# A two-layer attention kernel: spread rows, waits by head group, shared PSUM banks, a re-planned order, and half of the stacking transfers issued from ScalarE's queue

### What is the reference?

```python
x1 = layernorm(tgt, n1_g, n1_b)                      # layer 0; 16 heads of 16
q, k, v = split(x1 @ qkv_w.T)
scores = q @ k.T / sqrt(256); scores = where(kept(i) & kept(j), scores, -1e9); causal -> -inf
tgt = tgt + softmax(scores) @ v @ sa_out_w.T + sa_out_b
tgt = tgt + mha_cross(layernorm(tgt, n2_g, n2_b), ctx, ...)
tgt = tgt + relu(layernorm(tgt, n3_g, n3_b) @ ff_w1.T + ff_b1) @ ff_w2.T + ff_b2
q, k, v = tgt @ Wq + bq, ctx @ Wk + bk, ctx @ Wv + bv  # layer 1; 16 heads of 64
out = softmax(where(mask, -1e9, q @ k.T / 8)) @ v @ Wo + bo + tgt
return (out - mean) / sqrt(var + 1e-5) * ln_g + ln_b
```

### What does the change do?

The transfers that stack a block now write every sixth row of QS or KS (row = 6 times the row in the head, plus the slot) in place of 16 rows one below the other; the sum over rows is the same. The blocks are made in the order q, k of the first eight heads, then q, k of the other eight, q always through parts buffer 0 and k through buffer 1. The six transfers of each k block are issued from ScalarE's queue, those of q blocks from SyncE's as before. MAX and S wait for the two blocks that hold their group of heads in place of all four. The two PSUM banks that the cross scores (SC0, SC1) had alone join the three that the other products share. The planner's cost of a stacking goes from 1.5 us of issue and 2.5 of landing to 3.9 and 2.2, and its due times have new constants, so that the fixed order of every engine is another. The parts left out of the diff remove an unused function and add one that returns an empty list.

```diff
@@ -60,9 +60,9 @@
 KEEP_ROW = len(Q_SLOTS) * DH
 MAX_ROW = KEEP_ROW + 1
 
-BANKS_OF = {"o": (7,), "st": (0, 1), "sc": (2, 3), "any": (4, 5, 6)}
-RING = {n: r for r, names in (("any", "ATT LT1 LT2 LT3 XT4 PT0 PT1 SAO CAQ PV0 CO0 CO1 FF1 FF2 QKV MAX MT OT"),
-                              ("st", "S"), ("sc", "SC0 SC1")) for n in names.split()}
+BANKS_OF = {"o": (7,), "st": (0, 1), "any": (2, 3, 4, 5, 6)}
+RING = {n: r for r, names in (("any", "ATT LT1 LT2 LT3 XT4 PT0 PT1 SAO CAQ PV0 CO0 CO1 FF1 FF2 QKV MAX MT OT SC0 SC1"),
+                              ("st", "S")) for n in names.split()}
 PACKED_READER = {"PT0": "PV0", "PT1": "CO1"}
 
 
...
...
@@ -181,19 +179,19 @@
                     continue
                 n = 8 * b + 4 * hf + i
                 two = ((n - 2) // 8, (n - 2) // 4 % 2, (n - 2) % 4)
-                eng = "dve" if i < 2 else "act"
+                eng = "act" if i % 2 else "dve"
                 op(eng, "QKV", b, hf, i, 0.7, ("pe", "QKV", b, hf, i), ("dve", "LO", *two))
-                op("act", "HI", b, hf, i, 0.6, (eng, "QKV", b, hf, i), ("sp", "STK", *two))
+                op("act", "HI", b, hf, i, 0.6, (eng, "QKV", b, hf, i), ("act" if i % 2 else "sp", "STK", *two))
                 op("dve", "RE", b, hf, i, 0.74, ("act", "HI", b, hf, i))
                 op("act", "MI", b, hf, i, 0.6, ("dve", "RE", b, hf, i))
                 op("dve", "LO", b, hf, i, 0.72, ("act", "MI", b, hf, i))
-                op("sp", "STK", b, hf, i, 1.5, ("dve", "LO", b, hf, i), lat=2.5)
+                op("act" if i % 2 else "sp", "STK", b, hf, i, 3.9, ("dve", "LO", b, hf, i), *overwritten(b, hf, i), lat=2.2)
 
         for w in range(NW):
             hf, g = divmod(w, NG)
             n = b * NW + w
             before, two = divmod(n - 1, NW), divmod(n - 2, NW)
-            stacked = [("sp", "STK", b, x, i) for x in range(hf + 1) for i in range(4)]
+            stacked = [("act" if i % 2 else "sp", "STK", b, x, i) for x in range(hf + 1) for i in (g // 2 * 2, g // 2 * 2 + 1)]
             for m, (pieces, *_) in enumerate(MAX_JOBS[hf]):
                 us = sum(p[3] + P * p[5] for p in pieces) / 2400
                 op("pe", "MAX", b, w, m, us, *stacked)
@@ -204,7 +202,7 @@
             op("sp", "MD", b, w, 0, 0.35, ("act", "MT", b, w, 0), lat=2.2)
             for s, units in enumerate(SLOTS[hf]):
                 k = SLOT_OF[b, w, s]
-                begun = [("pe", "QKV", b, 1, 7), ("sp", "STK", b, 1, 2), ("sp", "STK", b, 1, 3)] if (w, s) in ((0, 0), (0, 1)) else []
+                begun = [("pe", "QKV", b, 1, 7), ("sp", "STK", b, 1, 2), ("act", "STK", b, 1, 3)] if (w, s) in ((0, 0), (0, 1)) else []
                 for u, pieces in enumerate(units):
                     us = sum(HALF - p[2] + P * p[4] if len(units) == 4 else 2 * P + P for p in pieces) / 2400
                     i = 4 * s + u
@@ -242,22 +240,24 @@
     return {k: (us, lat, [a for a in after if a in ops]) for k, (us, lat, after) in ops.items()}
 
 
-PERIOD, FIRST, STRETCH, EAGER = 345.0, 95.0, 2.0, 0.003
+PERIOD, FIRST, STRETCH, EAGER = 379.9067, 83.6077, 2.0, 0.003
+SELF_HALF, SELF_FIRST, SELF_STEP, MAX_AHEAD = 30.4166, 273.9245, 26.5733, 60.0
+PRE_NORM, PRE_SPLIT, PRE_HALF, FF_PLACE = 160.0, 181.7041, 21.4723, 1.0
 
 
 def group_due(name, b, t, i):
 
     begin = FIRST + PERIOD * b
     if name in ("MAX", "MSP", "MT", "MD", "S", "VAL", "EVO", "OT"):
-        ahead = 60.0 if name in ("MAX", "MSP", "MT", "MD") else 0.0
-        return (begin + 37.5 * (t - NG) if t >= NG else begin - PERIOD + 235.0 + 27.5 * t) - ahead
+        ahead = MAX_AHEAD if name in ("MAX", "MSP", "MT", "MD") else 0.0
+        return (begin + SELF_HALF * (t - NG) if t >= NG else begin - PERIOD + SELF_FIRST + SELF_STEP * t) - ahead
     if name in ("LX", "LN1", "NLN1", "LT1"):
-        return begin - PERIOD + 160.0 + 20.0 * (t // 4)
+        return begin - PERIOD + PRE_NORM + PRE_HALF * (t // 4)
     if name in ("QKV", "HI", "RE", "MI", "LO", "STK"):
-        return begin - PERIOD + 175.0 + 20.0 * t
+        return begin - PERIOD + PRE_SPLIT + PRE_HALF * t
     if name in ("LK0", "LV0", "LA1", "LVW", "LC"):
         return begin - 60.0
-    return begin + PERIOD / TT * (2 * t + 1 if name == "FF1" else t)
+    return begin + PERIOD / TT * (2 * t + FF_PLACE if name == "FF1" else t)
 
 
 def program_orders():
@@ -866,7 +866,7 @@
         orders, bank_of, *_ = program_orders()
         names = [(e, n) for e in orders for n in dict.fromkeys(k[0] for k in orders[e])]
         nth = {(e, n): {k[1:]: x for x, k in enumerate(k for k in orders[e] if k[0] == n)} for e, n in names}
-        made = {(e, n): sem(f"{e}_{n}") for e, n in names if e != "sp"}
+        made = {(e, n): sem(f"{e}_{n}") for e, n in names if e != "sp" and n != "STK"}
         got = {n: sem("got_" + n) for n in ("LK0", "LV0", "LA1", "LVW")}
         got_x, got_cur, got_max, stacked = ([sem(f"{n}{x}") for x in range(2)] for n in ("got_x", "got_cur", "got_max", "stacked"))
         y_stored, vec = sem("y_stored"), sem("vec")
@@ -957,13 +957,10 @@
                             after(sp, "dve", "NLN1", b, t - 2)
                         sp.dma_start(xin[:, t % 2, :], a["x"][b, t * P:(t + 1) * P, :]).then_inc(got_x[t % 2], 16)
                     elif name == "STK":
-
-                        x, f = i // 2, i % 2
-                        dst, slots = ((QS, Q_SLOTS), (KS, K_SLOTS))[x]
                         after(sp, "dve", "LO", b, t, i)
-                        for slot, part in enumerate(slots):
-                            sp.dma_start(dst[slot * DH:(slot + 1) * DH, t, f * 8:(f + 1) * 8, :],
-                                         parts[:, n % 2, part, :]).then_inc(stacked[n % 2], 16)
+                        for slot, part in enumerate(Q_SLOTS):
+                            sp.dma_start(QS[slot:len(Q_SLOTS) * DH:len(Q_SLOTS), t, i // 2 * 8:(i // 2 + 1) * 8, :],
+                                         parts[:, 0, part, :]).then_inc(stacked[0], 16)
                     elif name == "MD":
                         hf, g = divmod(t, NG)
                         after(sp, "act", "MT", b, t)
@@ -1033,14 +1030,14 @@
                             after(pe, "act", "LT1", b, 4 * t + u)
                         o = take(pe, name, b, t, i)
                         if i < 4:
-                            product(o[:], signal, [(wqkv[:, kk, i * P:(i + 1) * P], x1T[:, kk, :]) for kk in range(KD)])
+                            product(o[:], signal, [(wqkv[:, kk, (i % 2 * 2 + i // 2) * P:(i % 2 * 2 + i // 2 + 1) * P], x1T[:, kk, :]) for kk in range(KD)])
                         else:
                             product(o[:, 0:D], signal, [(x1T[:, kk, (i - 4) * P:(i - 3) * P], wqkv[:, kk, 2 * D:]) for kk in range(KD)])
                     elif name == "MAX":
                         hf, g = divmod(t, NG)
                         for x in range(hf + 1):
-                            for y in range(4):
-                                stack_done(pe, b, x, y)
+                            for y in range(2):
+                                stack_done(pe, b, x, g // 2 * 2 + y)
                         until(pe, 64, keep_ready)
                         o = take(pe, name, b, t, i)
                         for hd, y, k0, n, c, diag in MAX_JOBS[hf][i][0]:
@@ -1175,7 +1172,7 @@
                         after(act, "pe", "VAL", b - 1, NW - 1, len(SLOTS[1]) - 1)
 
                 for name, b, t, i in orders["act"]:
-                    signal = made["act", name]
+                    signal = made.get(("act", name))
                     n = 8 * b + 4 * t + i
                     if name == "LT1":
                         if t >= 4:
@@ -1191,13 +1188,18 @@
                     elif name == "QKV":
                         act.activation(V[:, 4 * t + i - 4, :, 0:DH], have(act, name, b, t, i)[:, 0:D].rearrange("p (h d) -> p h d", h=H), ACT.Copy).then_inc(signal, 1)
                     elif name == "HI":
-                        after(act, "dve" if i < 2 else "act", "QKV", b, t, i)
+                        after(act, "act" if i % 2 else "dve", "QKV", b, t, i)
                         if n >= 2:
                             stack_done(act, (n - 2) // 8, (n - 2) // 4 % 2, (n - 2) % 4)
                         act.activation(parts[:, n % 2, 0, :], qk[:, n % 2, :], ACT.Copy).then_inc(signal, 1)
                     elif name == "MI":
                         after(act, "dve", "RE", b, t, i)
                         act.activation(parts[:, n % 2, 1, :], qk[:, n % 2, :], ACT.Copy).then_inc(signal, 1)
+                    elif name == "STK":
+                        after(act, "dve", "LO", b, t, i)
+                        for slot, part in enumerate(K_SLOTS):
+                            act.dma_start(KS[slot:len(K_SLOTS) * DH:len(K_SLOTS), t, i // 2 * 8:(i // 2 + 1) * 8, :],
+                                          parts[:, 1, part, :]).then_inc(stacked[1], 16)
                     elif name == "MT":
```

(5 more changed lines are left out.)

### What does the profiler show before the change?

How to read it: one execution, slowest core, us unless ns; L and a number is a source line. 1 busy time by engine, 2 the same in 40 slices (tenths; PEclk the granted TensorE clock), 3 DMA queues, 4 the chain that set the end, 5 groups by cost and what they waited for, 6 DMA issues and landing times.

```text
span 1826.4 us, 27127 instructions
## 1 busy us (share of the span) xinstructions
PE 1628.3 (89%) x9754; PEld 1111.5 (61%) x9754; DVE 937.8 (51%) x1974; ACT 944.8 (52%) x2632; POOL 392.3 (21%) x565
## 2 busy tenths in 40 slices
PE   7765689999689999998679999997789999999996
PEld 5553344577457656666457566765556565778875
DVE  3553468625455675435345765444555666334432
ACT  3542146766345555655236655755345566555542
POOL 2012000224112112233012211332011221224322
PEclk9886789999889999999889999998899999999998
DMA  6355620002560010104530000026410000010000
GB/s 207 149 232 136 77 28 2 1 1 44 55 74 15 4 34 4 64 26 61 59 36 4 29 20 4 19 75 76 57 21 5 19 27 4 4 69 16 4 6 9
DMA packets 52081, 81.28 MB, mean 45 GB/s; under 512 B 8579, under 2 KB 45560, under 8 KB 49136
## 3 DMA queue, kind: packets, MB, share of 16 engines
q1 hardware_dynamic: 51952, 79.60, 20.5%
HBM read 33.53 MB, written 20.55 MB: 30 GB/s over the span
## 4 chain that ended last, share of the span: by engine, by line
PE 68%; DMA 7%; SPq 5%; DVE 5%; ACT 4%; issue 2%; POOL 0%; DVEq 0%; ACTq 0%
PE bank L1022 28%; PE bank L1081 8%; PE bank L1066 7%; PE bank L1048 6%; PE bank L1155 5%; SPq L965 5%; PE bank L1138 4%; PE bank L1128 3%; DMA QS<-U 3%; DMA KS<-U 3%; DVE mxp L1336 2%; PE bank L1111 2%; PE bank L1017 2%; PE bank L1069 2%; ACT prob L1251 1%
## 5 line engine op out<-in xcount | busy, mean ns | idle before, releaser
L1213 ACT ACTIVATE U<-bank 128x512 f32<-128x512 f32 x576 | 324.9, 605 | 178.8 <-PE bank L1069 69.4
L1336 DVE TENSOR_REDUCE mxp<-bank 128x1 f32<-128x512 f32 (+3 forms) x608 | 364.8, 654 | 101.8 <-PE bank L1050 81.5
L1251 ACT ACTIVATE prob<-bank,neg 128x77 f32<-128x77 f32 x1024 | 248.0, 339 | 120.3 <-DVE neg L1364 117.8
L1004 POOL TENSOR_TENSOR prob<-prob,rec 128x616 f32<-128x616 f32 x128 | 156.2, 1222 | 598.7 <-DVE rec L1374 598.0
L1048 PE MATMUL bank<-KS,QS 97*128 97x512 bf16 (+3 forms) x768 | 228.1, 349 | 44.3 <-DMA KS<-U 24.4
L1066 PE MATMUL bank<-QS,KS 99*128 99x512 bf16 (+3 forms) x768 | 218.5, 333 | 30.4 <-ACT U L1213 18.9
L1301 DVE TENSOR_TENSOR cur<-bank,cur 128x256 f32<-128x256 f32 x128 | 54.1, 423 | 309.9 <-PE bank L1022 309.6
L1364 DVE TENSOR_REDUCE neg<-bank 128x4 f32<-128x308 f32 x256 | 120.0, 471 | 143.7 <-PE bank L1022 141.2
L1048 PEld LDWEIGHTS bank<-KS,QS 97*128 97x128 bf16 x768 | 75.1, 102 | 164.9 <-DVE mxp L1336 86.0
L1022 PE MATMUL bank<-A,x4T 128*128 128x308 f32 x512 | 160.0, 438 | 2.5 <-ACT prob L1251 2.5
L987 POOL TENSOR_SCALAR norms<-norms 128x1 f32<-128x1 f32 x120 | 27.7, 231 | 603.6 <-DVE norms L1285 602.8
(11 more groups left out here) (165 smaller groups left out, 2421.7 us busy)
## 6 DMA issues: line engine op xcount, KB each, us to landing
QS<-U SPq DMA_DIRECT2D x96, 128.0 KB, 6.2
KS<-U SPq DMA_DIRECT2D x96, 128.0 KB, 5.8
scr_VW<-c_VW SPq DMA_DIRECT2D x4, 1280.0 KB
VW<-scr_VW SPq DMA_DIRECT2D x4, 1280.0 KB, 5.9
scr_A<-c_A SPq DMA_DIRECT2D x4, 1232.0 KB
A<-scr_A SPq DMA_DIRECT2D x4, 1232.0 KB
out_y<-cur SPq DMA_DIRECT2D x32, 128.0 KB, 1.7
U<-in_x SPq DMA_DIRECT2D x24, 128.0 KB, 2.0
```

What stands on the lines that cost most here:

```text
L1004: pool.tensor_tensor(x, x, rec16[:, k, i * half:(i + 1) * half].unsqueeze(2).broadcast_to([P, half, M]), ALU.mult).then_inc(signal, 1)
L1213: act.activation(probs[:, k % 2, i % 4, :], have(act, name, b, t, i)[:], ACT.Exp).then_inc(signal, 1)
L1251: last = act.activation(prob[k][:, h * M:(h + 1) * M], o[:, r * M:(r + 1) * M], ACT.Exp, bias=neg16[:, k, h:h + 1])
L1336: dve.reduce_max(mxp[:, t % 2, part, hd:hd + per, y], o[:, 0:per * w].rearrange("p (h n) -> p h n", h=per), AX.X).then_inc(signal, 1)
```

### How long did it take before?

| | before |
|---|---|
| time, median of 3 runs | 1830.3 us (1825.84 to 1830.6) |
| time of the profiled execution | 1828.05 us |
| its span | 1826.4 us |
| mean granted TensorE clock | 0.944 |
| PE busy | 1628.3 us (89%) |
| ACT busy | 944.8 us (52%) |
| DVE busy | 937.8 us (51%) |
| chain that ended last: PE / DMA / SPq | 68% / 7% / 5% |

### Faster or slower?

Faster: a run takes 7.1% less time than it did.

The changed kernel takes 1697.6 us (median of 4 runs, 1697.23 to 1699.42) against 1828.3 us before: ratio 0.9287, 95% interval 0.927 to 0.9305. That is 131 us less.

The account below looks back on a forecast made before the run. TensorE was taken to bound the kernel nearly everywhere, starving only around stackings. Sixteen pairs at 10.5 in place of 18 us save 120 us; three quarters, 90 to 95 us, were counted, giving 1735 us, range 1685 to 1795.

Parts of the forecast that it names:

- Where TensorE starves: Around each batch's stacking, four windows of 375 us hold about 160 us of idleness and lowered clock, the most to win.
- Spread rows make transfers land sooner: Stacking writes of 128 KB, landing after 6.2 us, should land in 2 to 4 us with rows over 96 partitions.
- q and k side by side make a pair cost 10.5 us in place of 18: Stacking: split 3 us, issue 3.9, landing 3 to 4 per pair of blocks; sixteen pairs save 120 us, three quarters counted.
- Waiting for two blocks starts the maxima earlier, inside that sum: After stacking, maxima wait for two blocks, not four; gain counted within the 120 us that sixteen pairs save.
- Shared banks and the new order at zero: PSUM banks shared with the cross scores and the engines' new fixed order were put at zero gain.
- ScalarE has time for its 96 issues: On ScalarE, 96 issues of 0.65 us each fall mostly where it is under 40% busy.
- The slower end that it feared: ScalarE's issues hold up exponentials and evictions, and the new order stalls TensorE, without shorter landing: 1850 us; slower 0.05.

### Why the time came near while three of its steps missed

The kernel got faster by 131 us (1828.3 to 1697.6) for two causes of nearly equal weight. Spread destination rows alone gave 78 us (1750.6), and the new plan of the engines' orders (due times, stacking costs and shared PSUM banks) gave 76 us on top of them (1674.8). The block order by head group, the waits for two blocks and the second queue, which complete the change, gave 23 us back. The prediction had 1735 us, between 1685 and 1795, and so a gain of about 95 us.

**Where TensorE starves: right in the main.** The prediction took 160 us of idleness and lowered clock, in four windows around the stackings, for the most that could be won. After the change windows of the same lengths lose 55 us (their length less TensorE's work at full clock), so 105 of the 131 us came from there. As a cap the 160 left something out: by the same reckoning the rest of the span lost 111 us before, of which 64 in its first 155 us, and 15 of these 111 went as well.

**Spread rows make transfers land sooner: right.** The prediction forecast a landing in 2 to 4 us in place of 6.2; it became 2.4 us with one queue and 3.2 and 3.6 with two. With the rows of the changed kernel put back, and no order touched, the time rose to 1768.3 us, one transfer took 1.23 us of all 16 DMA engines in place of 0.57, and ScalarE's waits for stackings went from 16 to 83 us in all. So the placement of the rows is shown to do it, by adding it alone and by taking it away; why it does is not shown.
The Trainium skill, page "SBUF — State Buffer", section "Door 1: The DMA port swizzle", says that DMA bandwidth hangs on how many of the 16 ports of SBUF the partitions reach, and its table puts rows 0 to 15 on 4 ports; an estimate from that table puts rows 0, 6, ... 90 on 13. The trace agrees in direction, with 1.23 us against 0.57, a factor of 2.2 and not the 13 to 4 of the estimate. The runs compare these two placements only, so they do not show that the ports are the reason.

**q and k side by side make a pair cost 10.5 us in place of 18: missed.** This step mis-sized the second queue. In batch 0 pairs came 12 us apart once the first was through, and they came 12 to 13 us apart with one queue as well: with all transfers issued from SyncE and all else as changed, the kernel took 1697.7 us, the same. The issue of a block takes about 4 us on either queue, but with one queue a transfer lands after 2.4 us in place of 3.2 to 3.6, so a part of what the second queue saves in issuing is lost in landing. A pair's twelve transfers at 0.57 us each would keep the DMA engines for 6.8 us, an estimate, nearly the 7.7 us that one queue needs to issue them; that this is what leaves the second queue so little to win was not tested. On ScalarE the second queue cut the waits for stackings from 33 to 16 us, and put 54 us of idleness behind its own issues in their place.
The Trainium skill, page "DMA: Bandwidth & Descriptors", section "Issuing engines are not separate DMA queues", says that transfers started from different engines run on the same 16 DMA engines and interleave, so that only the issuing time is saved. The trace agrees: landing rose from 2.4 us with one queue to 3.2 and 3.6 us with two.

**Waiting for two blocks starts the maxima earlier, inside that sum: not borne out.** Without the block order, these waits and the second queue, but with rows and plan, the kernel took 1674.8 us, 23 us less, and its windows around the stackings lost 36 us in place of 55. Under the old plan the same three parts cost 22 us (1772.9 against 1750.6 with the rows alone). Putting the transfers back on one queue changed nothing, so the block order with its waits, or the orders that the planner made of them, cost this. Which of these did was not separated.

**Shared banks and the new order at zero: missed.** This is the large error, a term left out without a reason. The changed kernel took 1772.9 us with the whole old plan, 1762.0 with only the old banks put back and 1727.7 with only the old due times. With the spread rows and the old plan, TensorE still lost 20 us in the 90 around the second batch's stacking, where the changed kernel lost 6 in 80, although transfers landed as soon in both. The costs of the parts, 64 and 30 us, do not add up to the 75 of the whole; each run had its orders planned anew, and how much of the 64 us is the banks themselves was not measured apart from that. Of these 64 us only 6 show as lost time around the stackings and 33 in the rest of the span (the remainder was not traced), so sharing the banks is not a matter of the stackings alone.

**ScalarE has time for its 96 issues: the size right, the harm not shown apart.** The prediction priced an issue at 0.65 us, and it took 0.63. The slower end that it feared, ScalarE blocked by issues, did not come. But with the issues taken off ScalarE the second queue went too, and the time did not move; what the issues alone cost, or the queue alone brought, these runs do not tell.

So it is in part luck that the time fell inside the range. 90 to 95 us were put down to rows and second queue together, of which the rows gave 78 and the queue with its issues on ScalarE none; the 76 us of the plan were left out; and the block order with its waits, counted as a help, took 23 us. The first and the last of these errors made up for half of the second.

### What carries over to other kernels?

Where a transfer writes only a few partitions, look at which ones: writing every sixth row in place of 16 neighbouring ones cut its DMA time by half here and was worth 78 us without touching an order. Where engines run a fixed order made by a planner, count a change of its costs, due times and buffers as a change of its own, and try it apart from the rest, since here it weighed as much as the hardware part and a part of the change cost 23 us unseen. Before adding a second issuing queue, look at what ends the wait: here it gained nothing, as transfers landed later and the engine that issued them stood behind its own issues.

### What did the runs show of the hardware?

A transfer of 128 KB into 16 partitions kept the 16 DMA engines 1.23 us with neighbouring rows and 0.57 us with every sixth row. With spread rows such a transfer landed after 2.4 us (median) when one queue issued them all, and after 3.2 and 3.6 us when two queues issued them side by side. The issue of such a transfer costs ScalarE 628 ns (median) and SyncE 605 ns, a little more than the 0.57 us for which the transfer with spread rows keeps the 16 DMA engines.
